# Padding of sorted expert regions: block stores from SyncE's queue in place of indirect stores from GpSimd

**Profile.** How to read it: one execution, slowest core, us unless ns; L and a number is a source line. 1 busy time by engine, 2 the same in 40 slices (tenths; PEclk the granted TensorE clock), 3 DMA queues, 4 the chain that set the end, 5 groups by cost and what they waited for, 6 DMA issues and landing times.

```text
span 2312.9 us, 66317 instructions
## 1 busy us (share of the span) xinstructions
PE 2176.1 (94%) x21772; PEld 1535.5 (66%) x21772; DVE 1683.1 (73%) x5803; ACT 1390.0 (60%) x2394; POOL 1008.2 (44%) x1456
## 2 busy tenths in 40 slices
PE   4899999999999999999999999999994699999997
PEld 4666666666666666666666666666652588888886
DVE  1588887877878787878778787878874466666664
ACT  0477777777777777777777777777773122222221
POOL 3023443334433343433343333433335466666665
PEclk9899999999999999999999999999997799999999
DMA  3222222222222222222222222223210577776674
GB/s 112 59 73 69 71 80 72 79 67 72 72 74 83 68 69 71 79 81 69 68 77 72 78 74 68 72 72 88 69 26 31 180 218 213 212 219 213 212 217 131
DMA packets 165681, 233.02 MB, mean 101 GB/s; under 512 B 70368, under 2 KB 115357, under 8 KB 165360
## 3 DMA queue, kind: packets, MB, share of 16 engines
q1 hardware_dynamic: 130992, 173.11, 26.1%
q0 software_dynamic: 34368, 55.99, 7.3%
HBM read 171.65 MB, written 56.91 MB: 99 GB/s over the span
## 4 chain that ended last, share of the span: by engine, by line
PE 67%; issue 15%; POOL 13%; DVE 3%; ACT 1%; POOLq 0%; SPq 0%; DMA 0%; DVEq 0%; ACTq 0%
PE job_bank L971 16%; PE pv_bank L1039 16%; PE pair_ps L1021 11%; POOL out L578 9%; PE job_bank L1063 7%; PE job_bank L996 5%; PE pv_bank L1033 3%; PE job_bank L1047 2%; PE pair_ps L1013 2%; PE job_bank L1056 2%; POOL gate L576 2%; PE job_bank L984 1%; POOL sorted_rows L559 1%; DVE normed L727 1%; ACT probs L610 0%
## 5 line engine op out<-in xcount | busy, mean ns | idle before, releaser
L610 ACT ACTIVATE probs<-pair_ps 128x546 f32<-128x546 f32 x1536 | 878.4, 625 | 322.2 <-PE pair_ps L1021 310.2
L971 PE MATMUL job_bank<-w_patch_sb,x_sb 128*128 128x196 f32 x2304 | 441.1, 343 | 10.3 <-DVE h L691 6.2
L559 POOL DMA_INDIRECT sorted_rows<-rows,place x384 | 394.2, 1027 | 104.5 <-issue 104.5
L1039 PE MATMUL pv_bank<-probs,w_sb 128*32 128x273 f32 x6144 | 434.5, 400 | 0.2 <-ACT probs L610 0.2
L971 PEld LDWEIGHTS job_bank<-w_patch_sb,x_sb 128*128 128x128 f32 x2304 | 392.3, 197 | 24.7 <-issue 18.4
L631 ACT ACTIVATE hidden<-pair_ps,w_sb 96x256 f32<-96x256 f32 x280 | 116.4, 465 | 424.8 <-PE pair_ps L1123 424.8
L1021 PE MATMUL pair_ps<-qb_T,qa_T 32*128 32x273 f16 x3072 | 333.6, 283 | 24.7 <-ACT probs_rest L610 18.7
L578 POOL DMA_INDIRECT out<-o_sb,in_sb x280 | 279.1, 997 | 110.8 <-issue 110.8
L1021 PEld LDWEIGHTS pair_ps<-qb_T,qa_T 32*128 32x128 f16 x3072 | 109.5, 91 | 274.7 <-ACT probs L610 93.9
L1039 PEld LDWEIGHTS pv_bank<-probs,w_sb 128*32 128x32 f32 x6144 | 174.7, 110 | 144.0 <-issue 17.2
L1123 PE MATMUL pair_ps<-turned,w_sb 96*96 96x256 f32 x1120 | 266.4, 381 | 0.0
(11 more groups left out here) (153 smaller groups left out, 3099.7 us busy)
## 6 DMA issues: line engine op xcount, KB each, us to landing
x_sb<-pieces SPq DMA_DIRECT2D x192, 384.0 KB, 3.5
w_sb<-experts SPq DMA_DIRECT2D x140, 336.9 KB, 3.4
in_sb<-sorted_rows SPq DMA_DIRECT2D x140, 200.0 KB, 2.5
txt_T_sb<-txt_T SPq DMA_DIRECT2D x64, 115.5 KB, 2.1
h<-txt SPq DMA_DIRECT2D x128, 48.0 KB
v_rest<-w_sb SPq DMA_DIRECT2D x384, 2.1 KB
sorted_rows<-rows,place POOLq DMA_INDIRECT x384
out<-o_sb,in_sb POOLq DMA_INDIRECT x280
```

The source lines that it names most:

```text
L559: pool.indirect_dma_start(sorted_rows, bass.IndirectOffsetOnAxis(place[0:n, s, t:t + 1], 0), rows[0:n, s, t, :], None).then_inc(scattered[ ...
L610: act.activation(out_, src, ACT.Exp, scale=DK ** -0.5).then_inc(exp_done, 1)
L971: ins = pe.matmul(bank[:, at:at + E4], x_sb[:, q % X_SLOTS, k], w_patch_sb[:, k, :], start=k == 0, stop=k == KP - 1)
L1039: ins = pe.matmul(pv_bank[32 * c:32 * c + 32, 0:T], values[:, at:at + 32], probs[:, half, c, t, :], start=False, stop=j == NG - 1 and t == 1)
```

**Starting point.**

- median of 3: 2317.34 us (2316.63 to 2318.75)
- profiled execution, its time and its span: 2314.62 us, 2312.9 us
- busy share PE, PEld, DVE, ACT, POOL: 94%, 66%, 73%, 60%, 44%
- chain that ended last, by engine: PE 67%, issue 15%, POOL 13%, DVE 3%
- mean granted TensorE clock: 0.972 of full speed
- TensorE busy 1780 to 1800, 1800 to 1820 us: 0.33 us, 8.15 us
- granted clock there, and 1820 to 1840 us: 0.50, 0.58, 1.00

**Computes.**

```python
h = concatenate([tok(x, W, b, pos), txt], axis=1)      # (128, 273, 192)
h = h + attn(layernorm(h), theta, W_combine)           # 12 heads of 8
idx = argmax(softmax(layernorm(h) @ router_w + router_b))
y = gelu(layernorm(h) @ w1[idx] + b1[idx]) @ w2[idx] + b2[idx]
out = h + y
```

**Modification.** SyncE stores the block of pad rows at the array's end once its work of the first stage is issued, and, once VectorE has written the regions' ends as integers (`region_end`), one block of 256 pad rows at each end, loaded into a register. GpSimd's stores of pads, and the places that VectorE computed for them, go. SyncE then waits for the table of tiles, fetches the weights of tiles 0 and 1, and only then waits for pads and scatters.

```diff
@@ tensors
-        pad_lane = sb("pad_lane", [128, TJ])
-        pad_place = sb("pad_place", [128, TJ, NE], i32)
+        region_end = sb("region_end", [1, NE], i32)
@@ SyncE, behind the first stage
-            sp.wait_ge(tiles_ready, 1)
-            sp.wait_ge(pads_stored, 16 * (TJ * NE + 1))
-            for s in range(SLOTS):
-                sp.wait_ge(scattered[s], 16 * NT * (B // SLOTS))
+            sp.dma_start(sorted_rows[NE * CAP:NE * CAP + TB, :].rearrange("(p j) r -> p j r", j=TJ),
+                         pad_rows[:, None, :].to_broadcast([128, TJ, ROW])).then_inc(pads_stored, 16)
+            sp.wait_ge(pads_ready, 1)
+            for e in range(NE):
+                end = sp.value_load(region_end[0:1, e:e + 1], min_val=e * CAP, max_val=e * CAP + B * T)
+                sp.dma_start(sorted_rows[bass.ds(end, TB), :].rearrange("(p j) r -> p j r", j=TJ),
+                             pad_rows[:, None, :].to_broadcast([128, TJ, ROW])).then_inc(pads_stored, 16)
+
+            def at_tile(tile):
+                col = tile.index()
+                return (sp.value_load(tile_at[0:1, 0, bass.ds(col, 1)], min_val=0, max_val=NE * CAP),
+                        sp.value_load(tile_at[0:1, 1, bass.ds(col, 1)], min_val=0, max_val=NE - 1))
+
+            def fetch_weights(k, expert):
+                sp.dma_start(w_sb[0:WP, k], experts[bass.ds(expert, 1)].rearrange("e p c -> (e p) c")).then_inc(rows_in[k], 16)
 
             def fetch(tile):
                 k = tile.slot
+                early = tile.reg is None and tile.base == 0
+                if early and k == 0:
+                    sp.wait_ge(tiles_ready, 1)
+                    for slot in range(2):
+                        fetch_weights(slot, at_tile(Tile(0, None, slot))[1])
+                    sp.wait_ge(pads_stored, 16 * (NE + 1))
+                    for s in range(SLOTS):
+                        sp.wait_ge(scattered[s], 16 * NT * (B // SLOTS))
                 if tile.past(SLOTS_B):
                     sp.wait_ge(rows_out[k], tile.in_slot(16 * TJ))
-                col = tile.index()
-                row = sp.value_load(tile_at[0:1, 0, bass.ds(col, 1)], min_val=0, max_val=NE * CAP)
-                expert = sp.value_load(tile_at[0:1, 1, bass.ds(col, 1)], min_val=0, max_val=NE - 1)
+                row, expert = at_tile(tile)
                 sp.dma_start(in_sb[:, k], sorted_rows[bass.ds(row, TB), :].rearrange(
                     "(p j) r -> p j r", j=TJ)).then_inc(rows_in[k], 16)
-                sp.dma_start(w_sb[0:WP, k], experts[bass.ds(expert, 1)].rearrange(
-                    "e p c -> (e p) c")).then_inc(rows_in[k], 16)
+                if not early or k >= 2:
+                    fetch_weights(k, expert)
@@ GpSimd, behind the first stage
-            pool.dma_start(sorted_rows[NE * CAP:NE * CAP + TB, :].rearrange("(p j) r -> p j r", j=TJ),
-                           pad_rows[:, None, :].to_broadcast([128, TJ, ROW])).then_inc(pads_stored, 16)
-            pool.wait_ge(pads_ready, 1)
-            for e in range(NE):
-                for k in range(TJ):
-                    pool.indirect_dma_start(sorted_rows, bass.IndirectOffsetOnAxis(pad_place[:, k, e:e + 1], 0),
-                                            pad_rows[:], None).then_inc(pads_stored, 16)
@@ VectorE, behind the first stage
-            for e in range(NE):
-                ins = dve.tensor_scalar(pad_place[:, :, e], pad_lane[:], region[:, e:e + 1], None, ALU.add)
-            ins.then_inc(pads_ready, 1)
+            dve.tensor_copy(region_end[:], region[0:1, :]).then_inc(pads_ready, 1)
```

More of the change, by code:

```diff
@@ L369, in early_fusion_kernel @@
         N_CONST_DMAS = 11
-        N_MADE = 67
+        N_MADE = 66
         block = ctx.enter_context(nc.Block())
@@ L504, in _ @@
             make(pool.iota(pad_rows[:, TOK_AT:TOK_AT + 1].bitcast(i32), [[0, 1]], base=NOWHERE, channel_multiplier=0))
-            make(pool.iota(pad_lane[:], [[128, TJ]], base=0, channel_multiplier=1,
-                           allow_small_or_imprecise_dtypes=True))
             make(pool.iota(tile_no[:], [[1, TILES]], base=0, channel_multiplier=0,
```

**Estimate beforehand.** Nothing can be computed between the stages until scatters and GpSimd's serial pad stores land; TensorE fills the second stage. Pads 11.0 us plus early weights 1 us make 12.0: 2317.3 - 12.0 = 2305.3 us, between 2301.0 and 2310.0.

**Effect.** Change in run time: -0.62%.

The changed kernel took 2303.14 us (2302.64 to 2304.68, 4 runs) beside 2317.8 us for the kernel before (a fourth execution added to the three above), a ratio of 0.9938 with a 95% interval of 0.9921 to 0.9955, that is 10.4 to 18.3 us less. The forecast was 2305.3 us.

The account below looks back on a forecast made before the run.

Parts of the forecast that it names:

- The pads hold up the second stage by 11.0 us: Between the stages, GpSimd's pad stores end at 1802.81 us, last scatter at 1791.83; taking them off GpSimd saves 11.0 us.
- SyncE can bear the stores: SyncE between stages: four pad stores, 1.3 us each, and two weight fetches from about 1783.5 end near 1792 us.
- The fetch follows the last scatter by the same 3.03 us as it had followed the last pad: SyncE's first second-stage fetch comes 3.03 us after GpSimd's last scatter, at about 1794.9 us in place of 1805.84.
- Early weights save another 1 us: Second stage's start: with weights fetched ahead, VectorE's first operation waits for the rows alone, estimated at 1 us more.
- An earlier start reaches the end whole: Second stage: TensorE is busy 100.00 of 100 us, so the whole earlier start reaches the end; the slow clock moves along.

Follow-up runs that it names:

- the repetition: The changed kernel, unchanged, measured again on one chip with the block stores alone, against the kernel before: 2306.03 us beside 2315.8, ratio 0.9960.

**Why the prediction was right, and which term was mis-sized.**

The main cause of the gain: GpSimd's nine pad stores, one after the other, stood between its last scatter and the first fetch of the second stage, and the change took all of them out of that stretch. From the end of the last scatter to the end of the span it was 521.1 us before and 510.2 and 509.9 in two traces of the changed kernel, so 10.9 to 11.2 us. (Block stores below are SyncE's stores of 256 pad rows at once; early weights are the weights of the first two tiles, fetched before the last scatter has landed.)

- **The pads hold up the second stage by 11.0 us.** Right. With the block stores alone, no weights ahead, the stretch was 510.6 and 510.1 us: 10.5 to 11.0 won. With the early weights alone and the pads left on GpSimd it was 520.0, and the time 2314.45 beside 2315.75 us, not told from no change. With the four block stores at the regions' ends issued only after the scatters had landed it was 516.9: most of the gain, 6.7 us, is that the stores run while GpSimd still scatters. Of the rest, 1.1 us is the block at the array's end, which GpSimd no longer issues, and about 2 us that four block stores on SyncE's queue take less time than eight indirect ones.
- **SyncE can bear the stores.** The forecast was that four stores and two weight fetches end near 1792 us, under the last scatters. Right, with less room than forecast. A pad store took 1.48 us per turn (first issued at 1782.86 us, fourth at 1787.31) for 1.3 forecast; the last weight fetch was issued by 1791.62 us, but from a start that came 1.6 us earlier than forecast (9.8 us for 8.5). SyncE still waited 1.8 us for the scatters.
- **The fetch follows the last scatter by the same 3.03 us as it had followed the last pad.** Here the step failed: it was 4.13 and 4.10 us, and 3.20 and 3.22 with the early weights taken out. So the early weights, two transfers of 336.9 KB issued beside the last scatter, cost 0.9 us there; the other 0.2 us is there without them. SyncE was waiting for that scatter, and the scatter was done later: the last DMA packets of GpSimd's queue ran 2.3 and 2.2 us behind its end with the weights, between packets of the weights on the same 16 DMA engines, and 1.4 us behind it without. That the fetch came at 1794.86 us, as forecast (1794.9), was chance: the last scatter had ended 1.1 us sooner.
- **Early weights save another 1 us.** This is the term that was mis-sized. VectorE's first operation did move from 3.72 to 2.48 us behind the fetch, but 0.9 us of it went into the later fetch; beside the block stores the weights are worth about 0.3 us (VectorE's start 6.61 us behind the last scatter for 6.87 and 6.96 without), and only with the pads on GpSimd, where the scatters weren't the last to land, 1.1 at the end. The forecast weighed SyncE's time for the early weights, but put no price on what their transfers delay.
- **An earlier start reaches the end whole.** Right. VectorE's start moved by 11.1 us against the last scatter, the end by 10.9; TensorE was busy in 100.00 of 100 us in the second stage before and after, and the slow clock at its start moved along, to full clock within 8.4 us of VectorE's first operation in both.

In sum 12.0 us were forecast, 10.9 to 11.2 shown in the traces, 14.7 measured first and 9.8 in the repetition. The first stage's own variation, which ended the last scatter anywhere from 1790.73 to 1798.33 us in seven traces, is enough for the difference between those two; that it is the cause is argued, since the executions behind the medians have no trace but one each.

The Trainium skill, "DMA: Bandwidth & Descriptors", section "Issuing engines are not separate DMA queues", says that transfers issued by different engines run on the same 16 DMA engines and interleave, and that several issuers save the time of issuing only. The traces agree on both sides: what was saved here is the time that GpSimd spent on issuing (an indirect pad store held it 1.27 us, from 1799.32 to 1800.59 for instance), and 0.9 us was lost again where packets of the early weights and of the last scatter ran mixed.

**What to carry to other kernels.**

Where a serial chain of stores separates two stages, look for the moment at which what they depend on is known; stores that need only that belong on an idle queue at that moment, under whatever the other engine is still doing. An early fetch is only free if nothing that is waited for lands beside it. And when the effect is a few microseconds in thousands, count from an event just ahead of the change to the end: here that gave 510.2 and 509.9 us for two traces of the changed kernel, 510.6 and 510.1 without the early weights, where the four spans differed by up to 8 us.

**What was not expected of the hardware.**

The first stage's length varies by up to 7.6 us (end of the last scatter from 1790.73 to 1798.33 us over seven traces), and the first traces of the changed kernel and of the one with the block stores but without early weights show where. Up to 1705.2 and 1706.4 us (the place of the same pair of images written) they are 1.2 us apart, at the last pair 7.6 (1781.62 and 1789.22). Two windows in between, busy times and clock, first the changed kernel, then the other:

```profile
1720.00:1730.00 10.00, 9.28 (x128) 5.21 (x127) 3.90 (x14) 7.78 (x15) 0.00 (x0) 0.99 0.08 23
1740.00:1750.00 10.00, 8.74 (x114) 3.93 (x106) 3.62 (x17) 7.26 (x15) 1.95 (x4) 1.00 0.02 3
```

```profile
1720.00:1730.00 10.00, 9.39 (x85) 3.79 (x78) 1.27 (x5) 5.37 (x11) 0.00 (x0) 0.58 0.08 23
1740.00:1750.00 10.00, 8.46 (x64) 2.97 (x62) 3.04 (x11) 5.49 (x10) 4.96 (x7) 0.60 0.08 23
```

TensorE is as busy in both, but with a granted clock near the 1.2 GHz level it gets 149 matmuls done there in place of 242. The stretch just before, 1710 to 1720 us, had TensorE busy only 6.7 of 10 us in both, at 0.67 and 0.74; what decides whether the clock is back at 2.4 GHz in the next ones wasn't tried. In the second trace of the changed kernel the same windows had 0.60 and 0.83, so it is not the kernel alone that decides it.
